# Normalizing each token chunk from the tile on the chip instead of reading it back from memory

**Profile.** One profiled execution on the slowest core, in us unless ns is written; L12 is line 12 of the kernel. 1 busy time (PEld: TensorE's weight loads), 2 busy tenths in 40 slices (PEclk: granted clock), 3 DMA queues, 4 the chain that ended last, 5 costly groups with the idle time before them and its releaser, 6 DMA issues.

```text
span 2928.9 us, 19743 instructions; the slowest of 8 cores (2892.3 to 2928.9 us)
## 1 busy us (share of the span) xinstructions
PE 1565.8 (53%) x5930; PEld 588.0 (20%) x5930; DVE 1106.3 (38%) x1281; ACT 677.1 (23%) x677; POOL 35.7 (1%) x58
## 2 busy tenths in 40 slices
PE   1699943334111135534722577778757887763241
PEld 1233411112000012212300122222212222221110
DVE  5322222222434455553599423322132233212431
ACT  0000000000000000000021476766347767630000
POOL 1000000001000000000000000000000000000100
PEclk9978966666555557667855677777867777777555
DMA  6010112225222211212100000000110000002524
GB/s 144 29 29 22 44 58 86 86 86 108 79 100 86 79 59 53 76 58 44 29 0 0 0 1 1 1 0 1 65 50 1 1 0 1 1 29 95 107 73 164
DMA packets 63802, 142.36 MB, mean 49 GB/s; under 512 B 23507, under 2 KB 25043, under 8 KB 63702
## 3 DMA queue, kind: packets, MB, share of 16 engines
q1 hardware_dynamic: 36870, 124.28, 12.6%
q0 software_dynamic: 26832, 16.82, 4.2%
HBM read 119.10 MB, written 37.75 MB: 54 GB/s over the span
## 4 chain that ended last, share of the span: by engine, by line
PE 45%; DVE 18%; DMA 14%; ACT 9%; issue 7%; DVEq 5%; SPq 1%; ACTq 0%; POOLq 0%
DMA xcb<-xb 9%; ACT fmA L1746 8%; PE pP L1772 6%; PE pP L1650 6%; PE pA L605 3%; PE pB L605 3%; PE pP L326 3%; DMA xb<-xcb 3%; PE pA L1732 2%; PE pA L1256 2%; PE pP L1732 2%; PE pB L1732 2%; PE pB L1256 2%; DVE xcb L672 2%; DVE h L1425 2%
## 5 line engine op out<-in xcount | busy, mean ns | idle before, releaser
L326 PE MATMUL pP<-ident,scb 128*128 128x128 bf16 x768 | 97.1, 307 | 830.7 <-DVE scb L408 402.8
L326 PEld LDWEIGHTS pP<-ident,scb 128*128 128x128 bf16 x768 | 74.4, 138 | 870.5 <-issue 870.5
L1746 ACT ACTIVATE fmA<-pA,cpool 128x1024 bf16<-128x1024 f32 x172 | 208.4, 1212 | 91.9 <-PE pA L1732 91.8
L1746 ACT ACTIVATE fmA<-pP,cpool 128x1024 bf16<-128x1024 f32 x170 | 206.0, 1212 | 91.4 <-PE pP L1732 91.3
L1746 ACT ACTIVATE fmA<-pB,cpool 128x1024 bf16<-128x1024 f32 x170 | 206.0, 1212 | 87.3 <-PE pB L1732 82.5
L1772 PE MATMUL pP<-fmA,h 128*64 128x512 bf16 x512 | 188.3, 548 | 4.5 <-ACT fmA L1746 2.7
L1650 PE MATMUL pP<-fmA,h 128*64 128x512 bf16 x512 | 184.4, 539 | 8.1 <-ACT fmA L1746 7.2
L393 ACT ACTIVATE nsc<-nsc 128x1 f32<-128x1 f32 x64 | 13.0, 203 | 749.6 <-DVE nsc L386 749.6
L1783 DVE COPY h<-pP 64x1024 f32<-64x1024 f32 x32 | 39.1, 1222 | 359.2 <-PE pP L1772 359.2
L381 DVE BATCH_NORM_STATS2 st<-xcb 128x6 f32<-128x512 f32 x64 | 44.4, 694 | 279.8 <-DMA xcb<-xb 268.6
L1732 PE MATMUL pA<-h 64*128 64x512 bf16 x344 | 121.2, 438 | 52.3 <-ACT fmA L1746 45.6
(11 more groups left out here) (214 smaller groups left out, 1982.9 us busy)
## 6 DMA issues: line engine op xcount, KB each, us to landing
xcb<-xb SPq DMA_DIRECT2D x128, 512.0 KB, 4.0
xb<-xcb SPq DMA_DIRECT2D x48, 512.0 KB, 2.6
xcb<-x SPq DMA_DIRECT2D x32, 512.0 KB, 4.7
y<-xcb SPq DMA_DIRECT2D x16, 512.0 KB, 2.9
skew<-h SPq DMA_DIRECT2D x16, 256.0 KB, 3.0
Wb<-aWk POOLq DMA_DIRECT2D x1, 2048.0 KB, 21.8
h<-aWv POOLq DMA_DIRECT2D x1, 2048.0 KB, 37.8
Wb<-aWq POOLq DMA_DIRECT2D x1, 2048.0 KB, 17.8
```

What stands on the lines that cost most here:

```text
L326: mmi = t.transpose(pTb[:, base + 128 * j:base + 128 * (j + 1)], src_bf[:, 128 * j:128 * (j + 1)], ident[:])
L1746: c.inc(s.activation(RB[:, 1024 * sc:1024 * (sc + 1)], ps[:], AF.Sigmoid, bias=cpool[:, 0:1], scale=cpool[:, 1:2]), "S", mark=m_sg)
```

**Old kernel.**

| what | value |
|---|---|
| time, median of 2 runs | 2910.02 us (2906.32 to 2913.72) |
| the profiled execution, its own time | 2930.45 us |
| its span, slowest core (core 1) | 2928.9 us |
| busy: TensorE, VectorE, ScalarE | 1565.8, 1106.3, 677.1 us |
| chain that ended last: TensorE, VectorE, DMA, ScalarE | 45%, 18%, 14%, 9% |
| of it DMA `xcb<-xb` and `xb<-xcb` (the page leaves buffer numbers out) | 9% and 3% |
| issue to landing, median: `xcb<-xb`, `xcb<-x`, `xb<-xcb` | 4.0, 4.7, 2.6 us |

**Computes.**

```python
x = x + _L0_attn_a_ref(_layernorm(x, axis=-1), Wq, bq, Wk, bk, Wv, bv)   # stage a
x = x + _L0_ffn_ref(_layernorm(x, axis=-1), Wg, A, B)                    # stage b
x = x + _L0_attn_b_ref(_layernorm(x, axis=-1), ...)                      # stage c, normalizes once more inside
x = x + _L0_ffn_ref(_layernorm(x, axis=-1), Wg, A, B)                    # stage d

def _layernorm(x, axis=-1, eps=1e-5):
    m = jnp.mean(x, axis=axis, keepdims=True)
    v = jnp.var(x, axis=axis, keepdims=True)
    return (x - m) / jnp.sqrt(v + eps)
```

**Change tried.**

`ln_fused` can be given the tiles (`stage`) in which the sums lie. It then has no load of its own and waits for the add of the chunk instead of for its store. `resid_out` rotates over four tiles (the two of `xcb` and the two of `xcb2`) and loads into one only after the store and the layer norm of the chunk that had it before. This is done at the ends of stages a and b. At the end of stage c the interleaving is taken out: the second half runs as the first does, with two PSUM slots in place of three, and all 16 chunks of the layer norm of stage d follow it, with their loads. Some waits for stores are added to later loads.

```diff
     def ln_fused(tag, src, mvbuf, invbuf, dst_fm, fm_guard, src_marks=None,
-                 inner=False, lazy=False):
+                 inner=False, lazy=False, stage=None):
...
+            if stage is None:
+                @op("y")
+                def _(y, tc=tc, lm=lm):
...
+            def xsrc(tc):
+                if stage is None:
+                    return xcb2[:, 1024 * (tc % 2):1024 * (tc % 2) + 1024]
+                return stage[tc % len(stage)]
 
             @op("v")
             def _(v, tc=tc, lm=lm, m_st=m_st):
-                c.wait(v, lm)
+                if stage is None:
+                    c.wait(v, lm)
+                else:
+                    c.wait(v, src_marks[tc])
                 v.drain()
-                xv = xcb2[:, 1024 * (tc % 2):1024 * (tc % 2) + 1024]
+                xv = xsrc(tc)
...
     def resid_out(tag, nk, emit_mms, resid_src, resid_dst, store_sem,
...
-                if tc >= 2:
-                    c.wait(y, stm[tc - 2])
+                if tc >= nst:
+                    c.wait(y, stm[tc - nst])
...
+                    if hook_apm is not None:
+                        c.wait(y, hook_apm[tc - nst])
...
                 c.dma(y, lambda: y.dma_start(
-                    out=xcb[:, 1024 * (tc % 2):1024 * (tc % 2) + 1024],
+                    out=xv_of(tc),
                     in_=xrows(resid_src, tc)), "m", mark=m_ld)
...
+    xs4 = [xcb[:, 0:1024], xcb[:, 1024:2048],
+           xcb2[:, 0:1024], xcb2[:, 1024:2048]]
...
-    lnB = ln_fused("ba", dxb0, mv1, inv1, fmA, qev[15], src_marks=a8_stm,
-                   lazy=True)
+    lnB = ln_fused("ba", dxb0, mv1, inv1, fmA, qev[15], src_marks=a8_evm,
+                   lazy=True, stage=xs4)
...
-    lnC = ln_fused("c2", dxb1, mv1, inv1, fmA, lnC_guard, src_marks=b_stm,
-                   inner=True, lazy=True)
+    lnC = ln_fused("c2", dxb1, mv1, inv1, fmA, lnC_guard, src_marks=b_evm,
+                   inner=True, lazy=True, stage=xs4)
...
-            ps, pn = c10rot[tcl % len(c10rot)]
+            ps, pn = pick(tc)
...
-            if th == 1:
-                lnD_box[0]["emit"]()
...
-    lnD = lnD_box[0]
+    last["scb1g"] = qn_prev["ss"]
+    tp_ping["prev"] = [d_chain[0], d_chain[0]]
+    lnD = ln_fused("da", dxb0, mv1, inv1, fmA, att_done[-1],
+                   src_marks=c10_stm, lazy=True)
     lnD["flush"]()
```

More of the change, by code:

```diff
@@ L362, in emit_chunk @@
             prev_mm = tp_m[tc - 1][0] if tc else None
[L364 to L367, removed]
-                if tc >= 2:
[L369 to L374, removed]
+            if stage is None:
+                @op("y")
+                def _(y, tc=tc, lm=lm):
+                    if src_marks is not None:
+                        c.wait(y, src_marks[tc])
+                    if tc >= 2:
+                        c.wait(y, ap_m[tc - 2])
+                    else:
+                        c.wait(y, lg)
+                    c.dma(y, lambda: y.dma_start(
+                        out=xcb2[:, 1024 * (tc % 2):1024 * (tc % 2) + 1024],
+                        in_=xrows(src, tc)), "m", mark=lm)
+            def xsrc(tc):
+                if stage is None:
+                    return xcb2[:, 1024 * (tc % 2):1024 * (tc % 2) + 1024]
+                return stage[tc % len(stage)]
             @op("v")
             def _(v, tc=tc, lm=lm, m_st=m_st):
-                c.wait(v, lm)
+                if stage is None:
+                    c.wait(v, lm)
+                else:
+                    c.wait(v, src_marks[tc])
                 v.drain()
-                xv = xcb2[:, 1024 * (tc % 2):1024 * (tc % 2) + 1024]
+                xv = xsrc(tc)
                 v.bn_stats(st6[:, 0:6], xv[:, 0:512])
@@ L467, in ln_fused @@
         obj = {"ev": ev_list, "i2": i2_m, "emit": emit_chunk,
-               "flush": flush}
+               "flush": flush, "ap": ap_m}
         if not lazy:
@@ L629, in resid_out @@
                   first_wait=(), tapname=None, load_guard=None, stm=None,
-                  hook=None, slots=2):
+                  hook=None, slots=2, evm=None, xstage=None,
+                  hook_apm=None, prev_stage=None, stage_guard=None):
         ev = []
@@ L634, in resid_out, with xv_of @@
         rot = [(pA, "pA"), (pB, "pB"), (pP1, "pP1")][:slots]
+        nst = len(xstage) if xstage else 2
+        def xv_of(tc):
+            if xstage:
+                return xstage[tc % nst]
+            return xcb[:, 1024 * (tc % 2):1024 * (tc % 2) + 1024]
         for tc in range(TC):
@@ L638, in resid_out @@
                                 mk(tag + "E"))
+            if evm is not None:
+                m_ev = evm[tc]
             m_st = stm[tc]
@@ L654, in _ @@
             def _(y, tc=tc, m_ld=m_ld):
-                if tc >= 2:
-                    c.wait(y, stm[tc - 2])
+                if tc >= nst:
+                    c.wait(y, stm[tc - nst])
                     if tapname is not None:
[L658 to L662, removed]
+                        c.wait(y, stm[tc - nst] + "t")
+                    if hook_apm is not None:
+                        c.wait(y, hook_apm[tc - nst])
+                else:
+                    if load_guard is not None:
+                        for m in (load_guard
+                                  if isinstance(load_guard, (list, tuple))
+                                  else (load_guard,)):
+                            c.wait(y, m)
+                    if prev_stage is not None:
+                        for lst in prev_stage:
+                            c.wait(y, lst[TC - nst + tc])
+                    if tc >= 2 and stage_guard is not None:
+                        c.wait(y, stage_guard)
                 c.dma(y, lambda: y.dma_start(
-                    out=xcb[:, 1024 * (tc % 2):1024 * (tc % 2) + 1024],
+                    out=xv_of(tc),
                     in_=xrows(resid_src, tc)), "m", mark=m_ld)
@@ L670, in _ @@
                 c.wait(v, m_ld)
-                xv = xcb[:, 1024 * (tc % 2):1024 * (tc % 2) + 1024]
+                xv = xv_of(tc)
                 c.inc(v.tensor_tensor(xv, ps[:], xv, ALU.add), "V", mark=m_ev)
@@ L678, in _ @@
                     out=xrows(resid_dst, tc),
-                    in_=xcb[:, 1024 * (tc % 2):1024 * (tc % 2) + 1024]), "m", mark=m_st)
+                    in_=xv_of(tc)), "m", mark=m_st)
                 if tapname is not None:
@@ L682, in _ @@
                         out=xrows(dtap[tapname], tc),
-                        in_=xcb[:, 1024 * (tc % 2):1024 * (tc % 2) + 1024]), "m", mark=m_st + "t")
+                        in_=xv_of(tc)), "m", mark=m_st + "t")
             if hook is not None:
@@ L899, in _emit @@
     a8_stm = [mk("a8W") for _ in range(TC)]
-    lnB = ln_fused("ba", dxb0, mv1, inv1, fmA, qev[15], src_marks=a8_stm,
-                   lazy=True)
+    a8_evm = [mk("a8E") for _ in range(TC)]
+    xs4 = [xcb[:, 0:1024], xcb[:, 1024:2048],
+           xcb2[:, 0:1024], xcb2[:, 1024:2048]]
+    xg_a = ln_guard["m"]
+    lnB = ln_fused("ba", dxb0, mv1, inv1, fmA, qev[15], src_marks=a8_evm,
+                   lazy=True, stage=xs4)
     a8_ev, a8_st = resid_out("a8", DC, a8_mms, dram["x"], dxb0, "dB",
@@ L904, in _emit @@
                              tapname="t_xa" if dbg else None,
-                             load_guard=qev[15], stm=a8_stm,
-                             hook=lnB["emit"], slots=3)
+                             load_guard=qev[15], stm=a8_stm, evm=a8_evm,
+                             hook=lnB["emit"], slots=3, xstage=xs4,
+                             hook_apm=lnB["ap"], stage_guard=xg_a)
     lnB["flush"]()
@@ L913, in ffn_phase @@
                   wguard, prev_tap=False, lnobj=None, out_stm=None,
-                  out_hook=None, out_ln_guard=None):
+                  out_hook=None, out_ln_guard=None, out_kw=None):
         wgb = salloc(tag + "wgb", [128, DC * NE], BF16, side="right")
@@ L1155, in ffn_phase @@
                                stm=out_stm, hook=out_hook,
-                               slots=(3 if out_hook is not None else 2))
+                               slots=(3 if out_hook is not None else 2),
+                               **(out_kw or {}))
         sfree(tag + "cwx")
@@ L1164, in _emit @@
     b_stm = [mk("boW") for _ in range(TC)]
+    b_evm = [mk("boE") for _ in range(TC)]
     lnC_guard = {"m": None}
-    lnC = ln_fused("c2", dxb1, mv1, inv1, fmA, lnC_guard, src_marks=b_stm,
-                   inner=True, lazy=True)
+    xg_b = ln_guard["m"]
+    lnC = ln_fused("c2", dxb1, mv1, inv1, fmA, lnC_guard, src_marks=b_evm,
+                   inner=True, lazy=True, stage=xs4)
     mB_st, mB_fmlast = ffn_phase("b", dxb0, dxb1, "t_xb" if dbg else None,
@@ L1171, in _emit @@
                                  out_hook=lnC["emit"],
-                                 out_ln_guard=lnC_guard)
+                                 out_ln_guard=lnC_guard,
+                                 out_kw=dict(evm=b_evm, xstage=xs4,
```

(13 more changed lines are left out.)

**Outcome.** Faster: a run takes 8.6% less time than it did.

The changed kernel takes 2655.82 us (median of 11 runs, 2653.34 to 2683.33) against 2907.82 us before (10 runs, 2903.44 to 2925.74). The ratio is 0.9144, 95% interval 0.9114 to 0.9173: 252 us less.

The account below looks back on a forecast made before the run. At the ends of stages a and b a serial loop through each chunk, not an engine, was taken to set the pace; 225 + 38 = 263 us saved, from 2910 to 2647 us, taken as 2645 us, range 2605 to 2685 us.

Parts of the forecast that it names:

- 225 us at the ends of stages a and b: Ends of stages a and b: removing store and load from the loop saves 16 x 7.05 + 16 x 7.04 = 225 us.
- 38 us at the end of stage c: End of stage c: dropping the interleaving saves 83 us and gives 45 us back, net 38 us.
- The store and the next load beside the loop: Stages a and b: next load, issued behind the store, needs under 5 us, hides in over 10 us; no new wait.
- the other outcome that the prediction named: Store and next load, in order on one queue, hold the loop at its old pace: 2955 us; slower given 0.01.
- 8 turns of 10.33 us: Stage c's end, second half: chunks fall from 16.97 to 6.64 us, 8 x 10.33 = 83 us saved.
- 45 us for eight chunks of the norm that now run alone: Stage d's layer norm: 8 chunks formerly hidden at stage c's end run alone at 5.57 us each, costing 45 us.
- The term that was mis-sized: Ends of stages a and b: VectorE's idle time between add and statistics, over 16 chunks per stage, saves 225 us.
- the expert weights of stage b: Stage b: weights loaded after the last stores may now be waited for, some microseconds once; left open.
- The clock: TensorE idles less between chunks, so its granted clock, five to six tenths, may move either way; small, left open.

**Why the prediction was right.**

**The main cause.** The prediction said 2645 us (2605 to 2685 us), a gain of 225 us at the ends of stages a and b and 38 us at the end of stage c; 2655.82 us were measured. The gain of 252 us is 215 us at the ends of stages a and b and 37 to 40 us at the end of stage c. In the first two, VectorE had to let each chunk's sum travel to memory and back before it could take its statistics, and the next chunk's matmul stood in program order behind the transposes of this chunk. The idle time from add to statistics was about 7 us in each of 32 chunks and is 0.15 us now. With the wait for the store alone put back (no load) the kernel took 2757.92 us in place of 2655.82 us: 102 us more, or 90 us by the medians over the 8 cores of its trace. The other 113 to 125 us are, by difference, the wait for the load. The chain of the kernel before has both in the turn whose idle time was 7.05 us, the store and then the load (start, us, what):

```profile
610.27 2.63 DMA xb<-xcb
613.07 3.97 DMA xcb<-xb
```

With the time around them that is 2.9 us until the load is issued and 4.1 us behind it, 94 and 132 us if all 32 chunks are like this one. On the page on DMA of the Trainium skill, "DMA: Bandwidth & Descriptors", the section "Anatomy of one DMA — SWDGE (gpsimd) path" fits one DMA as 2.0 us plus its bytes over 436 GB/s; for 512 KB that makes an estimate of 3.2 us, for a path other than SyncE's queue. The traces of before lie on both sides of it, 2.6 us for the store and 4.0 us for the load back.

**The store and the next load beside the loop.** The prediction took for granted that the next load, issued behind the store, would land within the shorter loop of over 10 us. It did: on every core, 31 of the 32 adds of stages a and b wait for their matmul, and one, the first of stage b, for its load. Even with the removed 512 KB load issued again per chunk, ahead of it in the queue and waited for by nobody, the kernel took 2657.30 us. So neither the 16.8 MB less traffic nor the contention that it made shows in the gain. The rotation over four tiles is none either: with two tiles the kernel took 2658.32 us. So the other outcome that the prediction named (store and next load hold the loop at its old pace, 2955 us) did not come.

**The end of stage c.** The prediction gave 8 turns of 10.33 us, 83 us, for the second half, which drops its interleaving, less 45 us for eight chunks of the norm that now run alone: net 38 us. The traces show 77.1 us less from the first to the last add and 40.5 us more behind it, net 36.6 us; with the interleaving and its third PSUM slot put back the kernel took 2695.43 us, 39.6 us more. That the net came out so well is in part luck. From the first to the last add are 7 turns, and behind the last add stand 16 chunks of the norm in place of 9, so it is 7 turns at 11.0 us saved and 5.8 us given back, where the prediction counted 8 turns at 10.33 and 5.57 us. One turn too many and a little too small a gain per turn offset each other. Rows of the kernel before show what an interleaved turn waited for.

```profile
2654.14 1.23 DVE L1868 TENSOR_TENSOR xcb<-pP,xcb 128x1024 f32<-128x1024 f32 x1 [4.74 <-PE pP L1816]
2655.50 0.32 SPq L1873 DMA_DIRECT2D xb<-xcb  x1
2656.01 0.32 SPq L372 DMA_DIRECT2D xcb<-xb  x1
...
2660.78 0.69 DVE L381 BATCH_NORM_STATS2 st<-xcb 128x6 f32<-128x512 f32 x1 [5.41 <-DMA xcb<-xb]
```

The norm's load (L372) is issued behind a store (L1873) that waits for the add, so it was not ahead of time although its chunk had been stored long before: VectorE waited for it, 41.9 us in 8 chunks, with the next matmul behind that. This wait of 5.2 us per chunk is also the size of the loss: an interleaved turn took 17.0 us, while a turn of each loop by itself takes 6.3 and 5.6 us, 11.9 us together. No run moved this load alone ahead of the store.

**The term that was mis-sized.** For stages a and b the prediction took the idle time of two chunks of the slowest core, 16 times each, 225 us; 215.1 us were saved (median of 8 cores). The traces name three parts. First, that core had the most idle time: 226.7 us over its 32 chunks, where the median of 8 cores is 222.1 us. Second, 0.15 us per chunk between the add and the statistics stays, 4.8 us in all. Third, the expert weights of stage b, loaded after the last stores of stage a, are now waited for, which happened on no core before: on the slowest core TensorE waited 2.3 us for the first and 2.0 us for the second, on another up to 7.4 us for one, in the median of the cores 4.1 us for both. The prediction had named this third part and given it no size. 222.1 - 4.8 - 4.1 makes 213.2 us; 215.1 us were measured, and the 2 us between stay open.

**The clock.** The prediction left open which way TensorE's granted clock would move when it idles less between chunks. From the first to the last matmul of stage a's end its mean rose, from 0.65 to 0.68 before to 0.74 to 0.76 after on the 8 cores. But the time at 2.4 GHz in it did not grow, 90 us before and 86 us after in the median of the cores; what went is time at 1.2 GHz, as the stretch fell from 279 to 176 us. TensorE was busy for 96.3 us in it before and 96.8 us after (medians), so its matmuls got no faster.

**What to carry to other kernels.**

Where a sum is stored and then loaded again by the next step, look at whether the loop over chunks waits for both; the price here was the two landing times in every turn, not the bandwidth, and reading the tile that is still on the chip removed it while the store went on beside. At the ends of stages a and b, taking the traffic away would have been worth nothing, and deeper rotation was worth nothing: count the waits that lie in the loop before counting bytes or buffers. An interleaving whose load stands in a queue behind a store that waits for the same turn's result hid nothing here; running the two loops one after the other was 37 to 40 us faster.

The waits of VectorE in the changed kernel show what is left:

```profile
DVE xcb L700 <- DMA xcb<-xb: 80.1, 17, 5.3
DVE xcb L1908 <- DMA xcb<-xb: 66.1, 13, 7.1
```

At the end of stage d (16 of the 17 waits at L700) and at the end of stage c (L1908) the add still waits about 5 us per chunk for the old `x`, whose load is issued behind the store of the chunk ahead of it. No run tried to issue it earlier.

**What the runs showed of the hardware that was not expected.**

In the profiled execution of either kernel, two cores (0 and 1 before, 6 and 7 after) reached the first add of stage a 27 us later than the six others, 423 against about 395 us, in work that the change doesn't touch. Both times they were among the slowest, and the spans of the two profiles lie 21 us above the median times of their kernels. Here are rows of busy time by engine from 100 to 262 us in the kernel before, on core 1 and then on core 2 (stretch, length, busy time of TensorE, its weight loads, VectorE, ScalarE and GpSimd with counts, granted clock, DMA share, GB/s).

```profile
100.00:262.00 162.00, 156.01 (x584) 56.38 (x584) 39.89 (x33) 0.00 (x0) 1.43 (x2) 0.84 0.09 13
...
100.00:262.00 162.00, 156.56 (x670) 61.35 (x668) 42.33 (x35) 0.00 (x0) 1.94 (x3) 0.97 0.11 20
```

Both cores keep TensorE busy for 156 of 162 us, but at a mean granted clock of 0.84 on core 1 and of 0.97 on core 2, and core 1 gets through 584 matmuls in place of 670. The clock records of the trace tell more than the mean: in this stretch core 1 stands at 0.8125 of full speed for 127.2 us and core 0 for 126.2 us, a level between 1.2 and 2.4 GHz, and the six others at no time. In the kernel after, cores 6 and 7 have 159.2 and 155.8 us of it before their first add of stage a, and the others none there. What brings this level about is open. For the comparison of two profiles it means that stretches are better compared as medians over the cores than on the slowest core of each.
